# Two graph convolutions that gather the same re-ordered edge blocks

### Which function is being tuned?

```python
x = x + segment_sum(edge_weight[:, None] * layernorm(x)[src_], dst_)
x = x + experts(layernorm(x))                      # top 2 of 8, 256 -> 1024 -> 256
# graph convolution, twice; src_, dst_ are the graph's own edges
h = x_ * (deg_out ** -0.5)[:, None]
h = h @ W
m = segment_sum(h[src], dst, num_segments=N)
h = m * (deg_in ** -0.5)[:, None] + b
# relu between the two, layer norm after the second, then x = x + h
x = x + ffn_on_the_top_half(layernorm(x))
```

### What was edited?

Both passes now use one order, the rank order, and one gather loop.

- **Edges re-blocked.** The edges are blocked anew along the rank order, so that here too 831 blocks give 880 items, and neighbouring tiles share a block. Two line arrays (`edge_lines` in DRAM: targets, sources) are copied on the chip; POOL fetches each item's 128 entries from an arbitrary offset (L791 of the new kernel), VectorE masks those outside the item's tile, and TensorE merges the sources of the items that share a block by products with 0/1 matrices (`merge_parts`, `SAME`, `NEXT`). This replaces the reload of the given blocks' sources (`SROW`), the turning of `RC2` in the routing part and its copies.
- **Both passes gather 831 blocks**, into a ring of U2 = 20 slots, with SP's relays in both.
- **The first linear layer** is no longer done ahead of `p1` for all tiles. `ln3` writes its rows straight to `conv1_rows`, and a pair's sum goes through `turned`, `linear1`, VectorE (`roots`, `hidden`) and a DMA per tile on ScalarE's queue (`send`) to `conv2_rows`, while the pass runs. `p1` has the form that `p2` had: one bank per item, one add per item on VectorE.
- `ACC` is cleared by GpSimd ahead of `p1` and pair by pair for `p2`; BETB is added to the residual in `p1`; the feed-forward weights are loaded ahead of `p1`.

```diff
-    UM = UC = 24
+    UM = 24
     U2 = 20
...
+        GCf = work[:, 0:U2 * (D + 1)]
...
+        HB = B2B[:, 0:4 * D].rearrange("p (s h d) -> p s h d", s=2, d=D)
...
-            sp.dma_start(SROW[:, 0:full, :], rec[0:full * P, 1, :].rearrange("(k i) j -> i k j", i=P)).then_inc(z("srow_in"), 16)
...
+            for to, a in ((fw1s, fw1), (fw2s, fw2)):
+                sp.dma_start(to, a.rearrange("(c p) h -> p c h", p=P)).then_inc(z("fw_in"), 16)
             for c in range(NCH):
-                sp.wait_ge(z("lin1"), (c + 1) * CH)
+                sp.wait_ge(*norms("ln3", "norm", c + 1))
                 sp.dma_start(nodes(conv1_t, c), XR[:, c % 2, :, :]).then_inc(z(f"rows_out{c % 2}"), 16)
...
-                    if k < NB4 - UC // 4:
+                    if k < NB4 - U2 // 4:
                         sp.wait_ge(z(f"{tag}_mm"), sp.value_load(ROW_L[:, k:k + 1], min_val=1, max_val=NI))
                         sp.sem_inc(z(f"{tag}_free"), 4)
...
+            relays("p2", iter(()))
...
+                    u = b_ % U2
+                    if b_ >= U2 and b_ % 4 == 0:
+                        pool.wait_ge(z(f"{tag}_free"), b_ - U2 + 4)
...
-            def gathers_by_rank(table):
-
-                for i in range(NI):
-                    u = i % U2
-                    if i >= U2 and i % 4 == 0:
-                        pool.wait_ge(z("p2_mm"), i - U2 + 4)
-                    g.indirect_dma_start(GC2[:, u, :], None, table,
-                                         bass.IndirectOffsetOnAxis(ap=source_rank(i), axis=0)
-                                         ).then_inc(z(f"conv_in{u // 4}"), 16)
...
+                for a_ in range(2):
+                    g.indirect_dma_start(RC2I[:, k, a_, :], None, lines.rearrange("a b j -> (a b) j"),
+                                         bass.IndirectOffsetOnAxis(ap=BLKI[:, k:k + 1], axis=1),
+                                         element_offset=a_ * (NBLK + 2) * P).then_inc(z("rec_out"), 16)
...
+            g.memset(ACCf, 0.0).then_inc(z("acc_zero"), 1)
...
-            pool.wait_ge(z("early_out"), 16 * (NCH - 1))
-            pool.wait_ge(z("last_out"), 32)
+            for k in range(2):
+                pool.wait_ge(z(f"hidden_out{k}"), 16 * sum(n for j, (_, n) in enumerate(for_tiles) if j % 2 == k))
             pool.wait_ge(z("p1_mm"), NI)
-            gathers_by_rank(conv2_t)
+            gathers("p2", conv2_t)
...
+                if c >= 2:
+                    act.wait_ge(*rows_out(c % 2, 1, c // 2))
+                ln_apply("ln3", c, lambda i: X[:, c * CH + i, :], lambda i: XR[:, c % 2, i, :])
...
+            def send(j):
+
+                r, n = for_tiles[j]
+                v = table_offsets(ACT_, ROW_P[:, r:r + n], T - 1)
+                act.wait_ge(z("hidden"), j + 1)
+                for h in range(n):
+                    act.dma_start(conv2_t[bass.ds(v[h] * P, P), :], HB[:, j % 2, h, :]).then_inc(z(f"hidden_out{j % 2}"), 16)
...
+                step(v.tensor_tensor(DK[:, 0:T - 1], BLS[:, 1:T], BLS[:, 0:T - 1], ALU.subtract))
+                for k in range(NIT):
+                    step(v.scalar_tensor_tensor(TJ[:, 0:T - 1], OFF[:, 1:T], J7[:, k:k + 1], DK[:, 0:T - 1],
+                                                ALU.is_le, ALU.mult, accum_out=KSL[:, k:k + 1]))
+                step(v.tensor_scalar(KSL, KSL, BLS[:, 0:1], float(P), ALU.add, ALU.add))
+                step(v.scalar_tensor_tensor(BLKI, ATK, float(P), KSL, ALU.mult, ALU.add))
...
+            def merge_parts():
+
+                v.wait_ge(z("rec_out"), 48 * NIT)
+                step(v.tensor_copy(RC2, RC2I))
+                yield
...
+                step(v.tensor_tensor(SAME, per_column(IOTA[:], NIT), in_columns(KSL, P), ALU.is_equal))
...
+                step(v.tensor_tensor(NEXT, per_column(IOTA[:, 0:48], NIT - 1), in_columns(KSL[:, 1:NIT], 48), ALU.is_equal))
+                v.engine_nop().then_inc(z("merge_set"), 1)
...
+                v.tensor_tensor(DG, per_column(IDENT[:], NIT), in_columns(ATB, P), ALU.mult).then_inc(z("pair_diag"), 1)
...
+                if q >= EARLY + 40:
+                    next(merge, None)
...
+            for k in range(2):
+                step(v.tensor_copy(INR[:, k * 4 * P:min(NIP, (k + 1) * 4 * P)], ps[6 + k][:, 0:min(4 * P, NIP - k * 4 * P)]))
+                n = min(4 * P, NBLK - k * 4 * P)
+                step(v.tensor_copy(BSRC[:, k * 4 * P:k * 4 * P + n], ps[4 + k][:, 0:n]))
...
-            for b in range(0, NIT, 2):
-                w_ = min(2, NIT - b)
-                bank = ps[4 + b // 2][:, 0:w_ * 2 * P].rearrange("p (k a j) -> p k a j", k=w_, a=2)
-                v.tensor_copy(RC2[:, b:b + w_, 0, :], bank[:, :, 0, :])
-                step(v.tensor_copy(RC2I[:, b:b + w_, 1, :], bank[:, :, 1, :]))
...
-                    step(v.scalar_tensor_tensor(ACC[:, t, 0:D], bank[:, 0:D], root, GB1B, ALU.mult, ALU.add))
-                    v.memset(bank, 0.0).then_inc(z("bank_ready"), 1)
-                    v.tensor_scalar(ACC[:, t, 0:D], ACC[:, t, 0:D], 0.0, DO[:, t:t + 1], ALU.max, ALU.mult
-                                    ).then_inc(z("hidden"), 1)
...
-            step(v.memset(ACCf[:, 0:(T - CH) * (D + 1)], 0.0))
...
+            def item_sum(tag, i):
+
+                if i % 4 == 0:
+                    offs2[:] = table_offsets(DVE_, ROW_R[:, i:i + 4], (T - 1) * (D + 1))
+                v.wait_ge(z(f"{tag}_mm"), i + 1)
+                if i:
+                    v.wait_ge(z("conv_add"), PASS[tag] * NI + i)
+                n = D + 1 if tag == "p1" else D
+                acc = ACCf[:, bass.ds(offs2[i % 4], n)]
+                v.tensor_tensor(acc, acc, ps[i % 4][:, 0:n], ALU.add).then_inc(z("conv_add"), 1)
+                if i == NI - 1:
+                    v.wait_ge(z("conv_add"), (PASS[tag] + 1) * NI)
+            offs2 = []
+
+            def roots(j):
+
+                r, n = for_tiles[j]
+                w_ = slice(r, r + n)
+                deg, low, root = RM[:, w_], T1[:, w_], DI[:, w_]
+                step(v.tensor_scalar(deg, ACC[:, w_, D], 1.0, None, ALU.max))
+                step(v.tensor_scalar(low.bitcast(I32), deg.bitcast(I32), 1, None, ALU.arith_shift_right))
+                step(v.tensor_scalar(root.bitcast(I32), low.bitcast(I32), -1.0, float(HALF_EXPONENTS), ALU.mult, ALU.add))
+                for _ in range(4):
+                    newton(root, low, deg, 0.0)
+
+            def hidden(j):
+
+                r, n = for_tiles[j]
+                tiles = table_offsets(DVE_, ROW_P[:, r:r + n], T - 1)
+                v.wait_ge(z("tile_mm"), pairs_before("p1") + j + 1)
+                if j >= 2:
+                    v.wait_ge(z(f"hidden_out{j % 2}"), 32 * (j // 2))
+                for h in range(n):
+                    ins = v.scalar_tensor_tensor(HB[:, j % 2, h, :], ps[5 - h][:, 0:D], DI[:, r + h:r + h + 1], GB1B, ALU.mult, ALU.add)
+                step(ins)
+                for h in range(n):
+                    ins = v.tensor_scalar(HB[:, j % 2, h, :], HB[:, j % 2, h, :], 0.0, DO[:, bass.ds(tiles[h], 1)], ALU.max, ALU.mult)
+                ins.then_inc(z("hidden"), 1)
+                step(v.memset(ACCf[:, r * (D + 1):(r + n) * (D + 1)], 0.0))
...
-            def item_products(tag):
-
-                pe.wait_ge(z("conv_one"), 1)
-                pe.wait_ge(z("conv_table"), 1)
-                def places(i):
-                    return (pe.value_load(ROW_N[:, i // 4:i // 4 + 1], min_val=1, max_val=NBLK),
-                            pe.value_load(ROW_E[:, i // 4:i // 4 + 1], min_val=1, max_val=T),
-                            table_offsets(PE_, ROW_CB[:, 2 * i:2 * i + 8], (UC - 1) * (D + 1)))
-                after = places(0)
-                for i in range(NI):
-                    if i % 4 == 0:
-                        need, zeroed, offs = after
-                        pe.wait_ge(z(f"{tag}_landed"), need)
-                        pe.wait_ge(z("bank_ready"), zeroed)
-                        pe.wait_ge(z("conv_oh"), i + 4)
-                    if i % 4 == 1 and i + 3 < NI:
-                        after = places(i + 3)
-                    at = nc.s_assert_within(offs[4 + i % 4], 0, (BANKS - 1) * 512, skip_runtime_bounds_check_because=IN_RANGE)
-                    ins = pe.matmul(banks[:, bass.ds(at, D + 1)], OHP[:, i % OHR, :],
-                                    GCf[:, bass.ds(offs[i % 4], D + 1)], start=False, stop=True, skip_group_check=True)
-                    if i % 4 == 3:
-                        ins.then_inc(z(f"{tag}_mm"), 4)
...
+            def places(i):
+                return (pe.value_load(ROW_N[:, i // 4:i // 4 + 1], min_val=1, max_val=NBLK),
+                        table_offsets(PE_, ROW_C[:, i:i + 4], (U2 - 1) * (D + 1)))
+            at_ = [None, None, None]
+
+            def item_product(tag, i):
+
+                if i == 0:
+                    at_[0] = places(0)
+                if i % 4 == 0:
+                    at_[1], at_[2] = at_[0]
```

(37 more changed lines are left out.)

405 lines of the change are left out of this document (161 added, 244 removed).

### What does the profiler show before the change?

One profiled execution on the slowest core, in us unless ns is written; L12 is line 12 of the kernel. 1 busy time (PEld: TensorE's weight loads), 2 busy tenths in 40 slices (PEclk: granted clock), 3 DMA queues, 4 the chain that ended last, 5 costly groups with the idle time before them and its releaser, 6 DMA issues.

```text
span 4760.7 us, 60419 instructions
## 1 busy us (share of the span) xinstructions
PE 3580.8 (75%) x14584; PEld 2769.1 (58%) x14584; DVE 2143.9 (45%) x6912; ACT 2033.6 (43%) x4776; POOL 2835.3 (60%) x2834
## 2 busy tenths in 40 slices
PE   4666688788697699999956665656647888787785
PEld 2443467576586588888943343434335666666664
DVE  8655577777566511111141121111235554445545
ACT  7333333333255322222254444444425666666662
POOL 1777777777700133333317777777757777777770
PEclk6877899999898899999987778777768999999997
DMA  3333588788797244444443333333343333333332
GB/s 105 124 120 122 170 259 264 220 263 261 227 292 256 94 108 108 117 108 108 130 152 111 112 112 111 111 111 112 112 146 104 105 105 104 105 105 105 105 105 65
DMA packets 328221, 673.29 MB, mean 141 GB/s; under 512 B 62877, under 2 KB 141149, under 8 KB 327756
## 3 DMA queue, kind: packets, MB, share of 16 engines
q0 software_dynamic: 145424, 363.94, 26.1%
q1 hardware_dynamic: 175340, 298.66, 20.9%
q10 hardware_dynamic: 7120, 6.82, 0.4%
HBM read 512.64 MB, written 164.38 MB: 142 GB/s over the span
## 4 chain that ended last, share of the span: by engine, by line
PE 42%; POOL 21%; issue 12%; DMA 7%; DVE 6%; ACT 2%; DVEq 1%; SPq 0%; POOLq 0%; ACTq 0%
POOL work L790 11%; POOL work L800 9%; PE banks L2195 8%; PE banks L2205 8%; PE banks L2119 7%; PE banks L2249 5%; PE banks L2106 3%; PE banks L2401 3%; DMA messages<-work,small 3%; DMA work<-conv_rows,tables 2%; PE banks L2354 2%; POOL messages L750 2%; PE banks L2345 2%; PE banks L2170 1%; DVEq L364 1%
## 5 line engine op out<-in xcount | busy, mean ns | idle before, releaser
L750 POOL DMA_INDIRECT messages<-work,small x880 | 909.2, 1033 | 315.9 <-issue 188.5
L800 POOL DMA_INDIRECT work<-conv_rows,tables x880 | 839.3, 954 | 295.2 <-issue 245.5
L790 POOL DMA_INDIRECT work<-conv_rows,tables x831 | 791.4, 952 | 341.6 <-issue 252.8
L2249 PE MATMUL banks<-work,reg_a 128*128 x1760 | 637.7, 518 | 432.3 <-issue 416.4
L2249 PEld LDWEIGHTS banks<-work,reg_a 128*128 128x128 f32 x1760 | 418.6, 253 | 651.3 <-issue 580.0
L871 ACT ACTIVATE work<-banks,tables 128x256 f32<-128x256 f32 x880 | 390.5, 474 | 770.5 <-PE banks L2106 519.2
L2106 PE MATMUL banks<-reg_b,reg_a 128*128 x1760 | 520.1, 439 | 225.5 <-ACT work L871 140.3
L2401 PE MATMUL banks<-work,reg_a 128*128 128x256 f32 x1760 | 513.5, 423 | 229.8 <-DMA work<-conv_rows,tables 138.3
L1927 DVE TENSOR_TENSOR reg_b<-reg_b,banks 128x256 f32 x880 | 371.0, 422 | 497.6 <-PE banks L2401 379.8
L2106 PEld LDWEIGHTS banks<-reg_b,reg_a 128*128 128x128 f32 x1760 | 344.4, 213 | 374.3 <-issue 333.9
L2401 PEld LDWEIGHTS banks<-work,reg_a 128*128 128x128 f32 x1760 | 341.5, 207 | 352.7 <-DMA work<-conv_rows,tables 197.6
(11 more groups left out here) (478 smaller groups left out, 5252.3 us busy)
## 6 DMA issues: line engine op xcount, KB each, us to landing
reg_b<-messages SPq DMA_DIRECT2D x350, 258.0 KB, 3.9
reg_a<-in_L_ffn_W_dram SPq DMA_DIRECT2D x57, 1024.0 KB, 5.1
b_rows<-messages SPq DMA_DIRECT2D x116, 258.0 KB
reg_a<-item_rows SPq DMA_DIRECT2D x110, 256.0 KB, 4.7
work<-conv_rows,tables POOLq DMA_INDIRECT x1711, 2.7
work<-messages SPq DMA_DIRECT2D x98, 258.0 KB, 3.5
messages<-work,small POOLq DMA_INDIRECT x880, 3.7
reg_b<-in_L_ffn_W_dram SPq DMA_DIRECT2D x8, 1024.0 KB, 11.8
```

The lines of the kernel that those rows point to most:

```text
L750: g.indirect_dma_start(msgs, bass.IndirectOffsetOnAxis(ap=PIDX[:, i % 32:i % 32 + 1], axis=0), G[:, u, :], None, bounds_check=BASES[2] + L ...
L790: g.indirect_dma_start(GC[:, u, 0:D], None, table, bass.IndirectOffsetOnAxis(ap=BSRC[:, b_:b_ + 1], axis=0)).then_inc(z(f"conv_in{u // 4}" ...
L800: g.indirect_dma_start(GC2[:, u, :], None, table, bass.IndirectOffsetOnAxis(ap=source_rank(i), axis=0)).then_inc(z(f"conv_in{u // 4}"), 16)
L2249: ins = pe.matmul(banks[:, bass.ds(at, D + 1)], OHP[:, i % OHR, :], GCf[:, bass.ds(offs[i % 4], D + 1)], start=False, stop=True, skip_grou ...
```

### What were the times without the change?

| what | value |
|---|---|
| median of 3 runs | 4767.02 us (4760.74 to 4768.85) |
| profiled execution: span | 4760.7 us; its own time is 4760.74 us, the fastest of the three, so nothing but the span stands in it |
| TensorE busy | 3580.8 us (75%) |
| VectorE busy | 2143.9 us (45%) |
| ScalarE busy | 2033.6 us (43%) |
| GpSimd busy | 2835.3 us (60%) |
| mean granted TensorE clock | 0.881 of full |
| HBM | 142 GB/s over the span |

### What was predicted before the run?

GpSimd's gathers, about 1.25 us each, were taken to pace both passes, with TensorE next. The terms summed to -79.5 us, from 4767 to 4688 us; the range for 8 in 10 was 4655 to 4750.

### What happened to the run time?

The edit saved 1.4% of the run time.

The changed kernel took 4700.23 us (median of 4 runs, 4693.51 to 4702.39) against 4767.94 us before: ratio 0.9856, 95% interval 0.9844 to 0.9868, so 63 to 74 us faster (the 4767.94 has one run more than the three of the section on the metric). Measured again later, the same kernel took 4690.71 us, ratio 0.9843 (0.9830 to 0.9857); the two intervals overlap. The forecast was 4688. The profiled execution has a span of 4691.9 us, 68.8 under the 4760.7 of before.

The account below looks back on a forecast made before the run.

Parts of the forecast that it names:

- What bounds the kernel: Both passes: their length is the count of gathers times GpSimd's pace of 1.25 us; TensorE is next.
- Second pass, -51: Second pass: 49 fewer gathers, but TensorE at 1.20 us an item sets the time, 1056 against 1107 us.
- rival B: Second pass: TensorE just above GpSimd's pace, 1.19 to 1.24 us an item; total 4688, chance 0.43.
- rival A: Both passes: GpSimd alone sets them, register loads covered; second pass -61, total 4677, chance 0.37.
- Tail, +2: After the last gather: last items end later behind the last landing by TensorE's lag, +2 us (0 to +6).
- Late sums, +1: Late sums: TensorE covers about 6.4 us of VectorE's merge_parts work; +1 us (0 to +4).
- Ahead of the first pass, -25: Before the first gather: norms go straight to writes, third chunk waits behind weight loads; -25 us (-32 to -18).
- First pass -3: First pass: stays at GpSimd's pace, 1.257 to 1.25 us a gather; -3 us, bounds -4 and +15.
- between the passes -1: Handover between the passes: the new chain is as long as before; -1 us (-6 to +8).
- routing -3: Routing: eight copies to RC2 go, four larger ones come, mostly behind a wait; -3 us (-5 to 0).
- messages +0.5: Messages: small VectorE steps for new tables +2 us, reload of sources and its casts gone -1.5 us.
- Rivals C and D: Second pass: C, exposed loads take the gain back, 4723 to 4750, chance 0.10; D, TensorE's clock falls, 4943, chance 0.10.

Follow-up runs that it names:

- e5: Changed kernel with 49 more gathers in the second pass, into a buffer that nothing reads; 4748.72 us, ratio 0.9965.
- e1: Changed kernel with every second gather of the second pass left out; 4664.77 us (a single run).
- e2: Changed kernel with TensorE's two register loads per four items written twice in the second pass (only the one-value load ran twice); 4716.84 us, ratio 0.9898.
- e5_atend: Changed kernel with all of merge_parts behind the last of the late sums on VectorE; 4696.08 us, ratio 0.9857.
- e4: Changed kernel with the two feed-forward weight loads behind the seven row writes on SyncE's queue; 4685.49 us, ratio 0.9835.
- e10: Changed kernel with e1's missing gathers and e2's doubled loads together; 4693.78 us.

### Why was the prediction right, and where it was off?

The direction, the size and the range held; the mechanism named as likeliest did not. By its own steps:

- **What bounds the kernel**: right. Both passes are the count of gathers times 1.25 to 1.26 us, before and after; e5 shows it for the second by putting the 49 back, and for the first it is read from the trace.
- **Second pass, -51 (rival B)**: it was rival A, -60.8: GpSimd waited for slots only 12 times, 5.7 us in all. The margin was thin. The forecast had TensorE at 1.09 + 0.11 = 1.20 us an item and GpSimd at 1.18; measured are 1.174 (e1) and 1.19, so the order of the two turned over. The term that was mis-sized is the exposed part of the register loads, 0.11 us an item in the forecast and 0.06 to 0.08 by the idle time ahead of the second items; the base of 1.09 held. It was not that the loads are covered, as rival A had it: with 0.46 us more for each four items GpSimd's waits for slots rose to 26.5 us (e2).
- **The queue under rival A**: the Trainium skill ("TensorE: Matmul & The Clock Gate", section "Architectural detail: the array is 16x 32x32, not 1x 128x128") gives TensorE a queue of 64. The trace agrees in part: about four fifths of the loads lie under other work, and 70.7 us of idle time stand behind them.
- **Tail, +2**: mis-sized, +10 with the last step. I had TensorE's lag in the text for the case that it sets the pace, and priced it at nothing else. GpSimd sets the pace of the pass, and yet the shorter lead of the last items over the last gather is paid in full, since nothing is behind it to hide it. From the first gather to the last add the second pass got only 1114.5 - 1064.7 = 49.8 us shorter, which is what B forecast (-51 and +2) for another reason.
- **Late sums, +1**: mis-sized, +7.3 (+4 to +8 over the nine profiles). I let TensorE's busy share of 175 in 189 us cover VectorE's pieces, and counted 6.4 us of them where there are 8.6; e5_atend shows that they cost what they take. In the round shown VectorE had 1.4 us beside its own steps (0.86 idle and the two pieces of 0.28), and the two new pieces needed 2.2.
- **Ahead of the first pass, -25**: -22.3. The wait of the third chunk came as told, 15 us where I had 13. e4 shows that the weights were only about half of it. (From 2419 for the third chunk, five chunks of 5.24 us end at 2445, not at 2443.5; that is 1.5 us of the difference.)
- **First pass -3, between the passes -1, routing -3, messages +0.5**: within 2 us each. That VectorE's root of a pair stands in front of adds did not slow the first pass: 1.252 us a gather.
- **Rivals C and D**: did not come. The clock in the second pass was 0.92 against 0.94 before, with register loads and four banks in turn; it did not go to the first pass's level. The Trainium skill's rule on short idle times ("TensorE: Matmul & The Clock Gate", section "A second HAM failure mode: psum-queue depth-cycling") has nothing for it in this trace but those 0.02. What the waits on the address instructions cost, C's argument, was not tested by itself.

In sum -68.8 by the spans, where -79.5 was forecast: the second pass gave 10 more, tail and late sums took 15 back, what was ahead of the first pass 3, and the small parts 2. By the medians it is -68, and by the second ratio -75. That the total came so near is in part luck: with rival A in the second pass the same sum would have given 4677, and the tail and the late sums, priced too low, made up for the loads, priced too high.

Open: how much of the tail is TensorE's own lag, why the late sums take 195 us in some profiles and 198 in others, and whether smaller pieces of `merge_parts` would be hidden; none was tried.

### What carries over to other kernels?

When one engine paces a long loop, count its instructions and multiply; then ask the runner-up for its own pace by taking the pacer's work away, as e1 did: here half of the gathers gone would give only 32 us more. A wait that the profile puts down to another engine can be the sequencer's own work: hold the end of the named instruction against the end of the loads before believing it. Count in the trace the instructions that an edit was meant to add: e2 and e10 added a third of what they were written to add. The lag of a follower at the end of a loop is paid once, even if the follower never sets the pace. And a side job on an engine that is 60% busy is not hidden if each round hands over to another engine: pieces of 0.28 us fitted into a round of 3.6 us here, pieces of 1.08 did not.

### What did the runs show that was not expected?

Register loads on TensorE's sequencer, 0.29 us for one value and 0.99 for four, left 0.32 us of idle time for each four items where feed-forward products are queued too, and 0.81 us in the first pass of the changed kernel (178.1 us in 220 groups); in the first pass of before, with 2.51 us of loads and only items queued, it was 1.9 us (416.7 in 220). The same kernel had two kinds of late sums, near 195 and near 198.5 us, and tails from 15.7 to 19.7 us.
